# A graph layer's bias moves from VectorE into the matrix product as a row of ones

**Trace summary.** The page is one execution under the profiler, slowest core; times in us unless marked ns, Lnnn a source line. Parts: engine busy times, 40 slices in busy tenths (PEclk is TensorE's granted clock), DMA queues, the critical chain, the costliest instruction groups (busy, mean ns, idle before and its releaser), DMA issues.

```text
span 956.0 us, 14967 instructions
## 1 busy us (share of the span) xinstructions
PE 944.3 (99%) x5293; PEld 843.6 (88%) x5293; DVE 704.3 (74%) x1322; ACT 498.9 (52%) x833; POOL 6.9 (1%) x24
## 2 busy tenths in 40 slices
PE   9999999999999999999999999999999999999998
PEld 8888888888888888888888888888888888888886
DVE  8998757777767767777677867777777777786774
ACT  7575545545555545555545555545555545555542
POOL 1000100000000000000000000000000000000000
PEclk9999999999999999999999999999999999999999
DMA  6200073222223232222222222232223222222301
GB/s 168 58 1 1 23 169 94 88 89 71 80 72 88 88 88 69 79 71 88 88 88 68 80 72 88 88 88 68 78 73 88 88 88 69 74 77 88 88 22 54
DMA packets 54781, 74.04 MB, mean 77 GB/s; under 512 B 3212, under 2 KB 36108, under 8 KB 54629
## 3 DMA queue, kind: packets, MB, share of 16 engines
q1 hardware_dynamic: 54704, 73.65, 26.0%
q10 hardware_dynamic: 50, 0.05, 0.0%
HBM read 72.41 MB, written 1.28 MB: 77 GB/s over the span
## 4 chain that ended last, share of the span: by engine, by line
PE 92%; DVE 4%; DMA 3%; ACT 1%; issue 0%; SPq 0%; DVEq 0%
PE y_ps L1048 15%; PE y_ps L1049 15%; PE y_ps L1050 15%; PE r_ps L1048 14%; PE r_ps L1050 14%; PE r_ps L1049 13%; PE y_ps L1062 2%; DMA w_raw<-in_w 1%; DMA acc<-in_x 1%; DVE oh_src L662 1%; PE y_ps L1145 1%; DVE oh_dst L666 1%; PE r_ps L1153 1%; PE y_ps L1148 1%; PE y_ps L1146 1%
## 5 line engine op out<-in xcount | busy, mean ns | idle before, releaser
L1048 PE MATMUL y_ps<-w_hi,h_hi 128*125 128x512 f32 x640 | 252.0, 394 | 0.0
L1049 PE MATMUL y_ps<-w_lo,h_hi 128*125 128x512 f32 x640 | 251.8, 393 | 0.0
L1050 PE MATMUL y_ps<-w_hi,h_lo 128*125 128x512 f32 x640 | 251.4, 393 | 0.0
L905 DVE TENSOR_TENSOR h_lo<-g,h_hi 128x314 fp32r<-128x314 f32 (+1 forms) x192 | 114.1, 595 | 143.6 <-ACT h_hi L514 143.6
L1050 PEld LDWEIGHTS y_ps<-w_hi,h_lo 128*125 128x125 f32 x640 | 118.5, 185 | 29.9
L1048 PEld LDWEIGHTS y_ps<-w_hi,h_hi 128*125 128x125 f32 x640 | 118.8, 186 | 9.5
L1049 PEld LDWEIGHTS y_ps<-w_lo,h_hi 128*125 128x125 f32 x640 | 118.5, 185 | 9.3
L1050 PE MATMUL r_ps<-s_hi,wt_lo 128*128 128x314 f32 x372 | 115.1, 309 | 0.0
L1048 PE MATMUL r_ps<-s_hi,wt_hi 128*128 128x314 f32 x372 | 114.5, 308 | 0.5 <-DVE u L983 0.5
L1049 PE MATMUL r_ps<-s_lo,wt_hi 128*128 128x314 f32 x372 | 114.0, 306 | 0.0
L610 ACT ACTIVATE g<-z,b_now 128x314 f32<-128x314 f32 x62 | 34.6, 559 | 146.0 <-DVE z L1005 146.0
(11 more groups left out here) (157 smaller groups left out, 1570.7 us busy)
## 6 DMA issues: line engine op xcount, KB each, us to landing
w_raw<-in_w SPq DMA_DIRECT2D x128, 512.0 KB, 3.6
b_all<-in_b SPq DMA_DIRECT2D x1, 1920.0 KB
acc<-in_x SPq DMA_DIRECT2D x1, 1200.0 KB
out_x<-acc SPq DMA_DIRECT2D x5, 240.0 KB
xt_raw<-in_w_gnn SPq DMA_DIRECT2D x1, 1024.0 KB, 11.9
xn<-in_a_vec SPq DMA_DIRECT2D x2, 240.0 KB
xn<-in_b_w SPq DMA_DIRECT2D x1, 240.0 KB
b_all<-in_b SPq DMA_DIRECT2D x1, 80.0 KB
```

The lines of the kernel that those rows point to most:

```text
L905: dve.tensor_tensor(h_lo[q % 2][:, tile, cols], g[:, tile, cols], h_hi[q % 2][:, tile, cols].bitcast(F32), ALU.subtract).then_inc(h_ready, 1)
L1048: pe.matmul(out_ap, lhs[0], rhs[0], start=start, stop=False, skip_group_check=onto)
L1049: pe.matmul(out_ap, lhs[0], rhs[1], start=False, stop=False, skip_group_check=onto)
L1050: return pe.matmul(out_ap, lhs[1], rhs[0], start=False, stop=stop, skip_group_check=onto)
```

**Old kernel.**

| what | us |
|---|---|
| median of 3 runs (lowest, highest) | 959.6 (958.29, 960.0) |
| the profiled execution's own time | 957.84 |
| its span | 956.0 |
| TensorE matmul busy (PE) | 944.3 (99%) |
| VectorE busy (DVE) | 704.3 (74%) |
| ScalarE busy (ACT) | 498.9 (52%) |
| granted TensorE clock, share of full speed | 0.999 |

**Task.**

```python
def _L0_gnn_ref(nodes, edge_index, W, b_w, a, b_a):
    h = nodes @ W + b_w                      # 625 x 512
    src, dst = edge_index[0], edge_index[1]
    s_dst = h @ a[:D_OUT]
    s_src = h @ a[D_OUT:]
    e = leaky_relu(s_dst[dst] + s_src[src] + b_a, negative_slope=0.2)
    w = exp(e)
    denom = segment_sum(w, dst, num_segments=N)
    alpha = w / denom[dst]
    return segment_sum(alpha[:, None] * h[src], dst, num_segments=N)

x = x + _L0_gnn_ref(_layernorm(x), edge_index, W, b_w, a, b_a)
x = x + _L0_ffn_ref(_layernorm(x)[None], ...)[0]   # 8 experts, 512 -> 2048 -> 512, gelu
```

**Change tried.** The hidden product of each block gets two further matmuls: a row of ones (1 x 125) times the high and the low half of the bias row (1 x 512). ScalarE and VectorE make these halves once, ahead of block 0's end. Scores, high half and low half then read the accumulator in PSUM, and there is no copy of h in SBUF; a block's accumulator comes free when its low half is made. On VectorE four of six pieces of the first expert weights' low halves (`front_lo`) move behind the graph stage; ScalarE makes two one-hot rows instead of one in steps 10 to 14; the leaky part of the exponent becomes one VectorE `tensor_scalar` and one exponential per block in place of two exponentials and a maximum, and these stand behind the last one-hot step; the router weights' low half moves ahead of the attention weights. The declarations of semaphores are left out of the diff.

```diff
@@ -53,7 +53,7 @@
 STEP = 4
 OH_STEPS = 3
 GROUPS = (7, 7, 6)
-ACT_ROWS = (1, 1, 2, 2, 2, 1, 1, 0, 0) + (1,) * 6 + (2,) * 4 + (0,)
+ACT_ROWS = (1, 1, 2, 2, 2, 1, 1, 0, 0) + (1,) + (2,) * 9 + (0,)
 WARM_UP = 9
 WIDE = 120
 PARTS = (slice(0, WIDE), slice(WIDE, TB))
@@ -111,7 +111,6 @@
             hg_hi = sb(gnn, "hg_hi", [TB, NB, D], F32R)
             hg_lo = sb(gnn, "hg_lo", [TB, NB, D], F32R)
 
-            h = xn[:, 0:2, :]
             a_bc = xn[:, 2:4, :]
             bw_bc = xn[:, 4, :]
 
@@ -119,14 +118,16 @@
             rwt_hi = sb(gnn, "rwt_hi", [P, DK, P], F32R)
             rwt_lo = sb(gnn, "rwt_lo", [P, DK, P], F32R)
             ba_bc = sb(gnn, "ba_bc", [TB, 1])
+            ones_row = sb(gnn, "ones_row", [1, TB], F32R)
+            bw_hi = sb(gnn, "bw_hi", [1, D], F32R)
+            bw_lo = sb(gnn, "bw_lo", [1, D], F32R)
             s_dst = sb(gnn, "s_dst", [TB, NB])
             s_src = sb(gnn, "s_src", [TB, NB])
             s_src_b = sb(gnn, "s_src_b", [TB, NB])
             s_src_s = sb(gnn, "s_src_s", [TB, NB])
             s_bc = sb(gnn, "s_bc", [TB, NP])
             ex_lin = sb(gnn, "ex_lin", [TB, NB, NP])
-            ex_sl = sb(gnn, "ex_sl", [TB, 2, NP])
-            scratch = ex_sl[:, 0, 0:D]
+            scratch = sb(gnn, "scratch", [TB, D])[:]
             ones_f = sb(gnn, "ones_f", [TB, TB])
             iota_src = sb(gnn, "iota_src", [TB, SW], F16)
             edge_i = sb(gnn, "edge_i", [TB, 2, EC], I32)
...
@@ -354,6 +357,7 @@
 
             pool.wait_ge(ve_ready, 1)
             pool.tensor_tensor(rstd[:], var_eps[:], minus_half[:], ALU.pow).then_inc(rstd_ready, 1)
+            pool.memset(ones_row[:].bitcast(F32), 1.0).then_inc(ones_row_ready, 1)
 
             for b in range(NB):
                 pool.wait_ge(ve_ready, 2 + b)
@@ -426,16 +430,14 @@
                     act.activation(FRONT_HI[m], FRONT_RAW[m], ACT.Copy).then_inc(front_hi_ready, 1)
 
             def h_hi_part(b):
-                act.wait_ge(hg_ready, b + 1)
-                act.activation(hg_hi[:, b, :], h[:, b % 2, :], ACT.Copy).then_inc(hg_hi_ready, 1)
+                act.wait_ge(score_ready, 2 * b + 2)
+                act.activation(hg_hi[:, b, :], r_ps[0:TB, (b + 2) % 3, :], ACT.Copy).then_inc(hg_hi_ready, 1)
 
             def exponentials(jb):
 
-                act.activation(ex_lin[:, jb, :], s_bc[:], ACT.Exp, bias=s_src_b[:, jb:jb + 1]).then_inc(ex_ready, 1)
-                if jb >= 2:
-                    act.wait_ge(ex_max, jb - 1)
-                act.activation(ex_sl[:, jb % 2, :], s_bc[:], ACT.Exp, bias=s_src_s[:, jb:jb + 1],
-                               scale=SLOPE).then_inc(ex_ready, 1)
+                act.wait_ge(relu_ready, jb + 1)
+                act.activation(ex_lin[:, jb, :], ex_lin[:, jb, :], ACT.Exp, bias=s_src_s[:, jb:jb + 1],
+                               scale=1.0 - SLOPE).then_inc(ex_ready, 1)
 
 
             act.wait_ge(iota_ready, 1)
@@ -458,6 +460,8 @@
                 act.wait_ge(w1_in[s], 16)
             act.wait_ge(w2_in[0], 16)
             weight_hi(0, 1, 2, 3, 4, 5)
+            act.wait_ge(vec_in, 112)
+            act.activation(bw_hi[:], bw_bc[0:1, :], ACT.Copy).then_inc(bw_hi_ready, 1)
             far(10)
             for b in range(NB):
                 h_hi_part(b)
@@ -474,13 +478,10 @@
             for jb in range(NB):
                 take_counts(1, jb)
             far(16)
-            act.wait_ge(sbc_copied, 2)
+            far(17)
+            far(18)
             act.wait_ge(scores_ready, 1)
-            exponentials(0)
-            far(17)
-            exponentials(1)
-            far(18)
-            for jb in range(2, NB):
+            for jb in range(NB):
                 exponentials(jb)
             for jb in range(NB - 1):
                 take_counts(2, jb)
@@ -692,15 +693,17 @@
             def scores(b):
 
                 dve.wait_ge(hg_done, b + 1)
-                if b >= 2:
-                    dve.wait_ge(hg_lo_ready, b - 1)
-                dve.tensor_tensor(h[:, b % 2, :], r_ps[0:TB, (b + 2) % 3, :], bw_bc, ALU.add).then_inc(hg_ready, 1)
-                dve.wait_ge(hg_ready, b + 1)
                 for s, half in ((s_dst, 0), (s_src, 1)):
-                    dve.tensor_tensor_reduce(out=scratch, in0=h[:, b % 2, :], in1=a_bc[:, half, :], scale=1.0,
+                    dve.tensor_tensor_reduce(out=scratch, in0=r_ps[0:TB, (b + 2) % 3, :], in1=a_bc[:, half, :], scale=1.0,
                                              scalar=0.0, op0=ALU.mult, op1=ALU.add,
                                              accum_out=s[:, b:b + 1]).then_inc(score_ready, 1)
                     dve.wait_ge(score_ready, 2 * b + half + 1)
+
+            def front_lo(*pieces):
+                for m in pieces:
+                    dve.wait_ge(front_hi_ready, m + 1)
+                    dve.tensor_tensor(FRONT_LO[m], FRONT_RAW[m], FRONT_HI[m].bitcast(F32),
+                                      ALU.subtract).then_inc(front_ready, 1)
 
             def graph_weight_lo(k):
                 dve.wait_ge(wg_hi_ready, k + 1)
@@ -709,12 +712,13 @@
 
             def graph_hidden_lo(b):
                 dve.wait_ge(hg_hi_ready, b + 1)
-                dve.tensor_tensor(hg_lo[:, b, :], h[:, b % 2, :], hg_hi[:, b, :].bitcast(F32),
+                dve.tensor_tensor(hg_lo[:, b, :], r_ps[0:TB, (b + 2) % 3, :], hg_hi[:, b, :].bitcast(F32),
                                   ALU.subtract).then_inc(hg_lo_ready, 1)
 
-            def exp_max(jb):
-                dve.wait_ge(ex_ready, 2 * jb + 2)
-                dve.tensor_tensor(ex_lin[:, jb, :], ex_lin[:, jb, :], ex_sl[:, jb % 2, :], ALU.max).then_inc(ex_max, 1)
+            def positive_part(jb):
+
+                dve.tensor_scalar(ex_lin[:, jb, :], s_bc[:], s_src_b[:, jb:jb + 1], 0.0, ALU.add,
+                                  ALU.max).then_inc(relu_ready, 1)
 
 
             dve.wait_ge(edges_in, 32)
@@ -761,11 +765,10 @@
             transposed_lo(3)
             transposed_lo(4)
             one_hot_step(9)
-            for m in range(FRONT_PIECES):
-                dve.wait_ge(front_hi_ready, m + 1)
-                dve.tensor_tensor(FRONT_LO[m], FRONT_RAW[m], FRONT_HI[m].bitcast(F32),
-                                  ALU.subtract).then_inc(front_ready, 1)
+            front_lo(0, 1)
             dve.wait_ge(vec_in, 112)
+            dve.wait_ge(bw_hi_ready, 1)
+            dve.tensor_tensor(bw_lo[:], bw_bc[0:1, :], bw_hi[:].bitcast(F32), ALU.subtract).then_inc(bw_ready, 1)
             for b in range(NB):
                 scores(b)
                 if b < NB - 1:
@@ -783,14 +786,15 @@
                 add_upper(1, jb)
             one_hot_step(16)
             one_hot_step(17)
-            exp_max(0)
             one_hot_step(18)
-            exp_max(1)
             one_hot_step(19)
-            exp_max(2)
+            dve.wait_ge(sbc_copied, 2)
+            for jb in range(NB):
+                positive_part(jb)
 
             def weights(jb):
 
+                dve.wait_ge(ex_ready, jb + 1)
                 dve.wait_ge(up_added, NB + jb + 1)
                 dve.wait_ge(dn_added, 2 * NB + jb + 1)
                 w = ex_lin[:, jb, :].rearrange("p (f n) -> p f n", f=2)
@@ -801,6 +805,10 @@
                 dve.tensor_tensor(attn_lo[:, jb, :], ex_lin[:, jb, :], attn_hi[:, jb, :].bitcast(F32),
                                   ALU.subtract).then_inc(attn_lo_ready, 1)
 
+            dve.wait_ge(ffn_vec_in, 48)
+            dve.tensor_scalar(rb_neg[:], rb_col[:], -1.0, None, ALU.mult).then_inc(rb_ready, 1)
+            dve.wait_ge(rt_hi_ready, 1)
+            dve.tensor_tensor(rwt_lo[:], rwt[:], rwt_hi[:].bitcast(F32), ALU.subtract).then_inc(rt_ready, 1)
             add_lower(2, 0)
             add_upper(2, 0)
             for jb in range(NB):
@@ -812,14 +820,7 @@
                     add_lower(2, jb + 1)
                     add_upper(2, jb + 1)
                 weights(jb)
-                if jb in (1, 2):
-                    exp_max(jb + 2)
             weights_lo(NB - 1)
-
-            dve.wait_ge(ffn_vec_in, 48)
-            dve.tensor_scalar(rb_neg[:], rb_col[:], -1.0, None, ALU.mult).then_inc(rb_ready, 1)
-            dve.wait_ge(rt_hi_ready, 1)
-            dve.tensor_tensor(rwt_lo[:], rwt[:], rwt_hi[:].bitcast(F32), ALU.subtract).then_inc(rt_ready, 1)
 
             def second_layernorm(b):
                 dve.wait_ge(agg_done, b + 1)
@@ -1014,7 +1015,9 @@
                 dve.wait_ge(p_done[3], done)
                 dve.tensor_tensor(z_b[:, 0:HW], u2[:], r_ps[:, 1, 0:HW], ALU.add).then_inc(c12_ready, 1)
 
+            front_lo(2, 3)
             token_sums()
+            front_lo(4, 5)
             hidden_lo(0, 0, 0)
             hidden_lo(0, 0, 1)
             leaf_probabilities()
@@ -1096,11 +1099,16 @@
                 if b < 3:
                     pe.wait_ge(xt_ready, b + 3)
                 else:
-                    pe.wait_ge(hg_ready, b - 2)
+                    pe.wait_ge(hg_lo_ready, b - 2)
```

(15 more changed lines are left out.)

**Forecast.** It took TensorE to bound 28 to 60 us and VectorE 62 to 77 us. Standstill 5.5 plus matmuls 2.35, less 3.0 recovered, plus 0.5 gave about +5.2 us: 964.8 us, 8 times in 10 between 962.6 and 967.2.

**Outcome.** The kernel now needs 1.1% more time.

The changed kernel took 969.08 us (median of 5; 968.74 to 972.48) against 958.67 us (median of 5), a ratio of 1.0109 with a 95% interval of 1.0098 to 1.0121: slower by about 10.4 us, twice what was forecast and above the range.

The account below looks back on a forecast made before the run.

Parts of the forecast that it names:

- That it gets slower, and where: TensorE, ahead of block 0's bias matmuls, falls behind VectorE early; +5.2 us in all, chance 0.90 of slower by over 0.2%.
- The standstill of 5.5 us: TensorE, through block 0's product at 30.8 us, waits for the bias halves, ready at about 36.3 us: about 5.5 us.
- TensorE at full clock after the standstill: Behind block 0's wait for the bias halves, the forecast had no term for a lower TensorE clock: 0 us.
- Ten matmuls at 0.235 us, 2.35 us in all: In the blocks' hidden products on TensorE, ten more bias matmuls at 0.235 us each add 2.35 us.
- 3.0 us of TensorE's idle time come back from 62 to 77 us, where it waited for VectorE, and the attention's start costs 0.5: At 62 to 77 us, 3.0 of 3.4 us idle returns through lighter VectorE work; later exponentials delay first attention weights 0.5.

**Why the prediction was wrong, and what the loss was.**

The change took the bias addition from VectorE and gave it to TensorE as ten more matmuls, and it was forecast to make the kernel 5.2 us slower. It made it 10.4 us slower (958.67 to 969.08 us). **The main cause is that TensorE, which bounds this stretch and works in program order, now stands still for 5.9 to 6.4 us waiting for the halves of the bias row: with the row loaded and split early, and all else as changed, the kernel took 962.54 us, and with such a wait of 6.48 us alone added to the kernel before it took 966.93 us against 959.46.** The second cause is the ten matmuls: without them, and without the wait, the kernel took 959.63 us, the same as before.

Three steps of the forecast failed, and a fourth was off a little. It had no term for the lower clock behind the standstill (2.4 to 2.9 us in two profiles), it let 2.5 us of lost time come back where 0.4 us did, it priced the ten matmuls at 2.35 us where they cost 3.85, and it put the standstill at 5.5 us where it was 5.9 to 6.4.

- **That it gets slower, and where.** Right. The chain was read rightly from the profile before: block 0's product is through at 30.8 us, and the bias halves come much later.
- **The standstill of 5.5 us.** Right in kind, small in size: 6.4 and 5.9 us in two profiles. I let VectorE's order set the end, with the vectors landed in time, since a bias addition at 37.9 us had followed its predecessor directly. That row only bounds the landing by 37.9 us. In the trace after, ScalarE waits 2.99 us for the last transfer and begins the high half at 35.70 us, and VectorE's low half waits 0.93 us for it.
- **TensorE at full clock after the standstill.** This step failed, since the forecast had no term for it. While TensorE stood still the granted clock fell from 1.00 to 0.50 (2.4 to 1.2 GHz), and the next count step took 5.35 and 4.78 us in two profiles, against 2.87 before; with the first bias pair the half clock cost 2.4 to 2.9 us there. The Trainium skill says under TensorE: Matmul & The Clock Gate, Part 1, that the clock is throttled by default and activity releases it; by that rule a standstill is paid twice. The trace agrees, with 0.50 in the idle stretch and for some 5 to 6 us behind it. Yet with 29 matmuls put into the wait the clock held there and the kernel still took 970.20 us in the median; in the profile a fall came later. One of its executions kept a mean clock of 1.000, with a span of 965.9 us, where the changed kernel had 966.9 to 970.7 in nine executions. So the clock is estimated at 1 to 5 us of the loss, and how much it is in the median execution stays open.
- **Ten matmuls at 0.235 us, 2.35 us in all.** This term was mis-sized: a pair costs 0.77 us, ten cost 3.85. I took the spacing within one product. In the trace after, the bias pair starts at 46.43 and 46.77 us behind a hidden matmul at 46.12, and the count step follows at 47.09: three steps of 0.31 to 0.34 us where there was one of 0.24. Taking the ten matmuls out of the kernel with early halves brought 962.54 to 959.63 us, and in the traces the scores were ready 4.0 us earlier.
- **3.0 us of TensorE's idle time come back from 62 to 77 us, where it waited for VectorE, and the attention's start costs 0.5.** Also wrong. From the broadcast of the scores, behind the last hidden product, to the end of the counts took 20.5 us where it had taken 22.9, so 2.4 come back. But the attention starts 1.4 us later than the counts end, as the exponentials now stand behind the last one-hot step, and its five blocks take about 0.6 us longer (15.2 against 14.6). Net of these some 0.4 us came back, not 2.5. VectorE's lighter work was therefore worth next to nothing: with neither wait nor matmuls the ratio to the kernel before was 0.9999, and some 0.7 us were gained in the executions that kept their clock.

For the second profile of the changed kernel the terms add up: 5.9 (standstill) + 2.4 (half clock) + 3.85 (ten matmuls) - 0.4 = 11.75 us, against 11.9 measured late in the attention, at the start of its last 20 sums of weights (the denominators). The forecast's terms were 5.5 + 0 + 2.35 - 2.5, which is 5.35 where it said 5.2. All four errors went the same way.

The reads of the accumulator in place of SBUF took no longer: a score product, which reads two tensors, took 0.69 us from PSUM as it had from SBUF. The Trainium skill (VectorE: DVE Perf Modes, "The perf-mode tier table") has float32 operations of two tensors at the slowest rate from SBUF and from PSUM alike. The trace agrees, with 0.69 us for both.

**What to carry to other kernels.**

When an operand is given to an engine that works in order and bounds its stretch, trace the whole way of that operand (transfer, both halves, each engine's place in its order) to the instruction that needs it; here a row of 2 KB, loaded and split early, was worth 6.5 us. Price a matmul of another shape put between two products by the spacing where the shape changes (0.31 to 0.34 us here), not by the spacing inside a product (0.23). And don't count on a later idle time to take up a delay: where it follows from a chain of dependences it moves along with the start of the chain. With the wait alone added to the kernel before, the chain was 8.5 us late ahead of such idle time and still 7.6 us late behind it.

**What the runs showed of the hardware.**

- The half clock is not tied to a standstill alone. With matmuls put into both new waits TensorE was busy throughout from 104 us, and the granted clock was 0.50 from 110 to 112 us all the same. Just before, from 106.5 to 108.7 us, TensorE had worked through 20 products of two columns each, the last denominators of the attention. The same 20 stand in every kernel here. A fall followed them in three of the eight profiles (this one, the first of the changed kernel, and the one without the bias matmuls) and none in the other five; why is open.
- The wait of 1.4 us ahead of the first denominators was followed by a fall in two profiles (with the first wait filled, and without the bias matmuls) and by none in three (both of the changed kernel, and the one with early halves).
- One row costs as much as 125. ScalarE's copy from SBUF took 0.63 us for 1 x 512 and for 125 x 512; VectorE's low half took 0.68 us for both; and a matmul that contracts over one row (0.31 to 0.34 us to the next start) was no cheaper than one over 128 (0.23).
